# Rows of the fixed experts from the counts alone, bias sums between the units, three tiles of the last stage shared with ScalarE and GpSimd

### What is the reference?

```python
def _L1_ffn_ref(x, Wg, bg, W1, b1, W2, b2, gamma, beta):
    B, S, D, H, E, K = (2, 1024, 512, 256, 64, 2)
    EPS = 1e-05
    probs = jax.nn.softmax(x @ Wg + bg, axis=-1)
    topk_vals, topk_idx = jax.lax.top_k(probs, K)
    sparse_w = jnp.sum(jax.nn.one_hot(topk_idx, E, dtype=probs.dtype) * topk_vals[..., None], axis=-2)
    h = jax.nn.relu(jnp.einsum('bsd,edh->bseh', x, W1) + b1)
    expert_out = jnp.einsum('bseh,ehd->bsed', h, W2) + b2
    out = jnp.einsum('bse,bsed->bsd', sparse_w, expert_out) + x
    mu = out.mean(-1, keepdims=True)
    var = ((out - mu) ** 2).mean(-1, keepdims=True)
    return (out - mu) * jax.lax.rsqrt(var + EPS) * gamma + beta
```

### What was edited?

Three things change. The slots of the fixed experts are worked out first, from 12 columns of the counts, and their row numbers (6 tiles) are ready before those of the others; the remaining 88 columns of the table are built between the first units, and the weights per token (SWW) after the first two hidden rows are taken out. The bias sums, which stood beside the residual sums (three tiles of them ahead of the second last unit), are now one product each after every second unit from 13 to 27; VectorE adds the product to H, and the residual sums stand together behind the last unit. The transposes of SWW follow units 9 and 11. In the last stage, tiles 1, 3 and 5 are scaled by ScalarE and added to X by GpSimd. Tables and row numbers also move to other places of SBUF and PSUM; those lines are left out here.

```diff
@@ -78,7 +78,10 @@
-SOONER = 3
+FT = FIXED // 2
+TURN_AT = (9, 11)
+HANDED = (1, 3, 5)
+BIAS_AT = [13 + 2 * m for m in range(T)]
...
-                sp.wait_ge(*count("out_ready", 2 * (q + 1)))
+                sp.wait_ge(*count("out_ready", len([m for m in range(2 * q + 2) if m not in HANDED])))
+                sp.wait_ge(*count("rows_added", T + len([m for m in range(2 * q + 2) if m in HANDED])))
...
@@ -599,6 +607,8 @@
                 return more_units
 
             for at_ in range(U, NS + AHEAD):
+                if at_ == FT:
+                    pool.wait_ge(*count("rows_ready", 4))
                 if at_ < NS:
                     gather1(at_)
                 if at_ >= AHEAD:
@@ -618,6 +628,9 @@
                     more_units = extra_units()
             pool.wait_ge(S("more_g_in"), more_units * 16 + 16)
             pool.sem_inc(S("pool_passed"))
+            for i, m in enumerate(HANDED):
+                pool.wait_ge(*count("rows_scaled", T + i + 1))
+                pool.tensor_tensor(X[:, m, :], X[:, m, :], H[:, m, :], ALU.add).then_inc(S("rows_added"), 1)
 
 
         @block.scalar
...
-            act.wait_ge(*count("swT_ready", 1))
-            for h in range(2):
-                act.activation(SWT[:, h * 512:(h + 1) * 512], PS[0:E1, 4 + h, :], ACT.Copy).then_inc(S("swT_done"), 1)
...
@@ -907,11 +917,19 @@
                     rows_T1(at_ + 2)
                 if at_ + 1 < NS:
                     hidden_T1(at_ + 1)
+                if at_ in TURN_AT:
+                    h = TURN_AT.index(at_)
+                    act.wait_ge(*count("swT_ready", h + 1))
+                    act.activation(SWT[:, h * 512:(h + 1) * 512], PS[0:E1, 4 + at_ % 2, :], ACT.Copy
+                                   ).then_inc(S("swT_done"), 1)
                 if at_ == LOOP_AT:
                     extra_units()
             act.activation(kmax[:, 0:1], epsc[:, 0:1], ACT.Sqrt)
             for m in range(T):
                 norm_root(4, m)
+                if m in HANDED:
+                    act.wait_ge(*count("out_scale", HANDED.index(m) + 1))
+                    act.activation(H[:, m, :], H[:, m, :], ACT.Copy, scale=rs[:, m:m + 1]).then_inc(S("rows_scaled"), 1)
 
...
+                if at_ - 2 in TURN_AT:
+                    pe.wait_ge(*count("swT_done", TURN_AT.index(at_ - 2) + 1))
+                if at_ - 2 in BIAS_AT:
+                    pe.wait_ge(*count("bias_joined", BIAS_AT.index(at_ - 2) + 1))
...
+            def sum_rows(bank, columns, first):
+                for a in range(2 * T):
+                    if a % T == 0:
+                        pe.wait_ge(*count("hot_ready", first + a // T))
+                    ins = pe.matmul(PS[:, bank, 256 + columns.start:256 + columns.stop], lane_hot[:, a, :],
+                                    tile_hot[:, a, columns], start=(a == 0), stop=(a == 2 * T - 1), skip_group_check=True)
+                ins.then_inc(S("rows_summed"), 1)
+
+            sum_rows(0, slice(0, FT), 1)
             pe.wait_ge(*count("ecol_ready", 1))
             tr(7, E1, ecol[0:E1, :], 1).then_inc(S("erow_ready"), 1)
...
-            pe.wait_ge(*count("sww_ready", 1))
-            for m in range(T):
-                ins = tr(4 + m // 4, (m % 4) * P, SWW[:, m, :], E1)
-            ins.then_inc(S("swT_ready"), 1)
+
+            def turn_weights(at_):
+                h = TURN_AT.index(at_)
+                if h == 0:
+                    pe.wait_ge(*count("sww_ready", 1))
+                pe.wait_ge(*count("ey_done1", at_ + 1))
+                for m in range(4 * h, 4 * h + 4):
+                    ins = tr(4 + at_ % 2, (m % 4) * P, SWW[:, m, :], E1)
+                ins.then_inc(S("swT_ready"), 1)
 
             pe.wait_ge(*count("rows_ready", 2))
-            pe.wait_ge(*count("swT_done", 2))
-            pe.wait_ge(*count("table_ready", 3))
-            for at_ in range(2):
-                rows_T1(at_)
+            rows_T1(0)
+            pe.wait_ge(*count("placed_read", 1))
+            rows_T1(1)
             hidden1(0)
             hidden_T1(0)
-            def sum_rest(m):
-                pe.matmul(PS[:, SUM_BANK[m], :], ident[:, :], H[:, m, :], start=True, stop=False)
-                pe.matmul(PS[:, SUM_BANK[m], :], SWT[:, m * P:(m + 1) * P], B2R1[:, :], start=False, stop=False)
+            pe.wait_ge(*count("table_ready", 3))
+
+            def bias_rows(at_):
+                m = BIAS_AT.index(at_)
+                if m == 0:
+                    pe.wait_ge(*count("bias_in", 16 * 11))
+                    pe.wait_ge(*count("swT_done", 2))
+                pe.wait_ge(*count("ey_done1", at_ + 1))
+                pe.matmul(PS[:, 4 + at_ % 2, :], SWT[:, m * P:(m + 1) * P], B2R1[:, :], start=True, stop=True
+                          ).then_inc(S("bias_summed"), 1)
 
             for at_ in range(NS):
                 if at_ + 2 < NS:
                     rows_T1(at_ + 2)
-                if at_ == NS - 3:
-                    rows_out1(at_)
-                    pe.wait_ge(*count("bias_in", 16 * 11))
-                    pe.wait_ge(*count("eT_done1", NS))
-                    pe.wait_ge(*count("eh_done1", PLACE[SPLIT[-2]] + 1))
-                    for m in range(SOONER):
-                        sum_rest(m)
                 if at_ + 1 < NS:
+                    if at_ == 2:
+                        pe.wait_ge(*count("rows_ready", 4))
                     hidden1(at_ + 1)
-                if at_ != NS - 3:
-                    rows_out1(at_)
+                rows_out1(at_)
                 if at_ + 1 < NS:
                     hidden_T1(at_ + 1)
+                if at_ == 0:
+                    sum_rows(3, slice(FT, MAXT), 3)
+                if at_ in TURN_AT:
+                    turn_weights(at_)
+                if at_ in BIAS_AT:
+                    bias_rows(at_)
                 if at_ == LOOP_AT:
                     extra_units()
 
             pe.wait_ge(*count("eh_done1", NS))
             pe.wait_ge(*count("hid_done1", len(SPLIT)))
-            for m in range(SOONER, T):
+            pe.wait_ge(*count("bias_joined", T))
+            for m in range(T):
                 if m == 6:
                     pe.wait_ge(*count("ey_done1", NS - 1))
                 if m == 7:
                     pe.wait_ge(*count("ey_done1", NS))
-                sum_rest(m)
...
+            def slot_parts():
+                step(dve.tensor_copy(at_i[:, 0, :], at[:, 0, :]))
+                settle()
+                step(dve.tensor_scalar(at_i[:, 1, :], at_i[:, 0, :], C.bit_length() - 1, None, ALU.logical_shift_right))
+                settle()
+                step(dve.tensor_copy(at[:, 1, :], at_i[:, 1, :]))
+                settle()
+                step(dve.scalar_tensor_tensor(at[:, 2, :], at[:, 1, :], -float(C), at[:, 0, :], ALU.mult, ALU.add))
+                settle()
+
+            def lanes(half):
+                return dve.tensor_tensor(lane_hot[:, half, :], iota_h[:, 0:C].unsqueeze(1).to_broadcast([P, T, C]),
+                                         at[:, 2, half].unsqueeze(2).to_broadcast([P, T, C]), ALU.is_equal)
+
+            def row_numbers(sums, columns):
+                step(dve.tensor_scalar(rows[:, 0, columns], sums, 0.0, float(8 * N), ALU.is_equal, ALU.mult))
+                settle()
+                step(dve.scalar_tensor_tensor(rows[:, 1, columns], sums, -1.0, rows[:, 0, columns], ALU.add, ALU.add))
+                settle()
+                step(dve.tensor_scalar(rows[:, 2, columns], rows[:, 1, columns], float(N), float(-N), ALU.is_ge, ALU.mult))
+                dve.tensor_copy(rows_i[:, 1, columns], rows[:, 1, columns]).then_inc(S("rows_ready"), 1)
+                settle()
+                step(dve.tensor_tensor(rows[:, 0, columns], rows[:, 1, columns], rows[:, 2, columns], ALU.add))
+                settle()
+                dve.tensor_copy(rows_i[:, 0, columns], rows[:, 0, columns]).then_inc(S("rows_ready"), 1)
+
             dve.wait_ge(*count("ranked", 1))
             room = PS[:, 3, E1:2 * E1]
+            placed = PS[:, 1, :].rearrange("p (t e) -> p t e", t=T)
+            wide = lambda row: row.unsqueeze(1).to_broadcast([P, T, E1])
+
+            step(dve.tensor_tensor(fix_over, placed[:, :, 0:FIXED], fix_room.unsqueeze(1).to_broadcast([P, T, FIXED]), ALU.is_ge))
+            step(dve.tensor_scalar(fix_at, placed[:, :, 0:FIXED], float(C), None, ALU.add))
+            settle()
+            step(dve.scalar_tensor_tensor(fix_at, fix_over, float(4 * N), fix_at, ALU.mult, ALU.add))
+            settle()
+            for c, o in enumerate((O1, O2)):
+                step(dve.tensor_tensor(fix_sel[:, c * T:(c + 1) * T, :], fix_at, o[:, :, 0:FIXED], ALU.mult))
+            settle()
+            step(dve.tensor_reduce(at[:, 0, :], fix_sel, AX_X, ALU.add))
+            settle()
+            slot_parts()
+            fix_hot = tile_hot[:, :, 0:FT]
+            step(dve.tensor_tensor(fix_hot, iota_h[:, 1:FT + 1].unsqueeze(1).to_broadcast([P, 2 * T, FT]),
```

(113 more changed lines are left out.)

### What does the profiler show before the change?

One profiled execution on the slowest core, in us unless ns is written; L12 is line 12 of the kernel. 1 busy time (PEld: TensorE's weight loads), 2 busy tenths in 40 slices (PEclk: granted clock), 3 DMA queues, 4 the chain that ended last, 5 costly groups with the idle time before them and its releaser, 6 DMA issues.

```text
span 879.3 us, 12395 instructions
## 1 busy us (share of the span) xinstructions
PE 738.7 (84%) x3738; PEld 473.9 (54%) x3741; DVE 415.6 (47%) x895; ACT 282.0 (32%) x717; POOL 173.7 (20%) x169
## 2 busy tenths in 40 slices
PE   4799996999989589869899999999259897796795
PEld 3333443877774244664387788788235564453232
DVE  6587886405676811256255784433832111111127
ACT  3687875116432121102213443202013232221110
POOL 1012212000040443444000000000034544242100
PEclk9899997999998889858899999999559998998898
DMA  8600000000019269670010010002968999999534
GB/s 268 201 0 0 1 0 1 0 1 1 1 64 367 96 197 370 182 258 0 4 46 2 1 49 1 1 0 104 396 230 332 405 407 403 401 356 408 219 116 178
DMA packets 51157, 133.35 MB, mean 152 GB/s; under 512 B 9467, under 2 KB 10379, under 8 KB 51105
## 3 DMA queue, kind: packets, MB, share of 16 engines
q1 hardware_dynamic: 43984, 120.06, 36.3%
q0 software_dynamic: 7120, 12.61, 5.1%
HBM read 120.31 MB, written 20.97 MB: 161 GB/s over the span
## 4 chain that ended last, share of the span: by engine, by line
PE 66%; DVE 14%; DMA 10%; SPq 4%; issue 3%; ACT 2%; POOL 0%; ACTq 0%; DVEq 0%; POOLq 0%
PE PS L954 14%; PE PS L986 5%; PE PS L921 5%; PE PS L1044 4%; PE PS L1378 4%; PE PS L1046 4%; DMA CT<-in_L_ffn_W_dram 4%; PE PS L1312 3%; PE PS L1056 3%; PE PS L1367 3%; PE PS L1178 3%; DMA W<-in_L_ffn_W_dram 2%; PE PS L1075 2%; PE PS L1077 2%; SPq L429 2%
## 5 line engine op out<-in xcount | busy, mean ns | idle before, releaser
L563 POOL DMA_INDIRECT XN<-tok_scratch,rows_i x31 | 32.1, 1036 | 242.5 <-DVE rows_i L2027 224.4
L1641 DVE TENSOR_SCALAR XN<-iota_h,edge_c 128x1024 f16 x156 | 66.9, 490 | 20.9 <-PE PS L1046 16.6
L921 PE MATMUL PS<-ident,XN 128*128 128x128 f32 x274 | 48.9, 312 | 28.1 <-DVE XN L1538 21.7
L921 PEld LDWEIGHTS PS<-ident,XN 128*128 128x128 f32 x274 | 39.0, 192 | 55.2 <-issue 43.8
L1044 PE MATMUL PS<-XN,B 128*128 x156 | 60.6, 389 | 7.4 <-ACT B L686 4.2
L1046 PE MATMUL PS<-XN,B 128*128 x156 | 60.6, 388 | 0.0
L1843 DVE COPY B<-PS 128x512 f32<-128x512 f32 x31 | 21.4, 692 | 76.1 <-PE PS L1367 50.4
L571 POOL DMA_INDIRECT chosen_scratch<-B,rows_i x31 | 31.2, 1007 | 99.2 <-DVE B L1843 64.4
L627 ACT ACTIVATE sd<-mv,epsc 128x1 f32<-128x1 f32 x40 | 11.6, 292 | 122.1 <-DVE mv L1523 91.4
L1836 DVE COPY XN<-PS 128x256 f32<-128x256 f32 x19 | 8.1, 425 | 85.6 <-PE PS L1312 85.6
L505 POOL TENSOR_TENSOR X<-X,BC 128x512 f32<-128x512 f32 x16 | 22.4, 1403 | 122.5 <-DVE XN L1538 115.0
(11 more groups left out here) (379 smaller groups left out, 1655.5 us busy)
## 6 DMA issues: line engine op xcount, KB each, us to landing
later<-in_L_ffn_W_dram SPq DMA_DIRECT2D x48, 512.0 KB, 10.2
W<-in_L_ffn_W_dram SPq DMA_DIRECT2D x42, 512.0 KB, 13.9
CT<-in_L_ffn_W_dram SPq DMA_DIRECT2D x40, 512.0 KB, 15.2
later<-in_L_ffn_w_dram SPq DMA_DIRECT2D x20, 512.0 KB, 8.3
W<-in_L_ffn_w_dram SPq DMA_DIRECT2D x12, 512.0 KB, 11.4
CT<-chosen_scratch SPq DMA_DIRECT2D x8, 512.0 KB, 7.5
W<-in_L_mix_w_qkv_dram SPq DMA_DIRECT2D x3, 1024.0 KB, 12.2
X<-in_x_dram SPq DMA_DIRECT2D x4, 512.0 KB, 5.3
```

The costliest lines, as they stand in the source:

```text
L563: pool.indirect_dma_start(G1[u], None, toks[1], bass.IndirectOffsetOnAxis(ap=rows_i[:, 0, c:c + 1], axis=0), bounds_check=N - 1, oob_is_er ...
L921: return pe.transpose(PS[0:w, bank, c0:c0 + rows], in_, ident[0:rows, 0:rows])
L1641: ins = dve.tensor_scalar(onehot_s[:, ds((v & 1) * 4 + j, 1), :], iota_h[:, :], edge_c[:, 0, ds(group * 4 + j, 1)], None, ALU.is_equal)
```

### How long did it take before?

| what | before |
|---|---|
| median of 3 runs | 879.29 us (876.18 to 879.73) |
| the profiled execution | 881.02 us, span 879.3 us |
| busy share of the span | PE 84%, DVE 47%, ACT 32%, POOL 20% |
| chain that ended last, by engine | PE 66%, DVE 14%, DMA 10% |
| small VectorE steps on the slot numbers, 625.7 to 627.4 | 0.20 to 0.30 us each |
| last matmul of the last unit ends | 843.3 us |
| last tile's final step (VectorE) starts | 875.28 us |

### What was expected?

The prediction took three stretches to set the end: the way to the expert units, the sums between two late units, and VectorE's last stage. It summed 879.3 - 9 - 6 - 2 + 2 = 864 us, range 858 to 871.

### What happened to the run time?

The edit saved 1.2% of the run time.

The changed kernel takes 868.37 us (median of 4 runs, 865.47 to 870.78) against 879.51 us (4 runs, 876.18 to 880.24): ratio 0.9881, 95% interval 0.985 to 0.9912, so 10.5 us less by the ratio. The prediction said 864 us with a range of 858 to 871.

A forecast was written before the change was run, and what follows sets the result against it.

The forecast's parts named there:

- the first term: Way to the expert units: early row numbers of the fixed experts end unit 0 and move the stream 9 us earlier.
- the 4 us of weights: Between the first units: VectorE's work on weights before unit 0 is taken out, so unit 0 ends near 653.
- The step on the bias sums: Near the end: three tiles' sums between two units, from 828.41 to 834.73, go and save 6 us.
- The 2 us charged for their new places: Units 13 to 27: eight bias products and their waits for VectorE cost 2 us, as TensorE idles behind loads there.
- The step on the last stage: Last stage on VectorE: three tiles lose the final 0.75 us step, about 2 us, if GpSimd's additions do not slow VectorE.
- The strongest way to slower: TensorE stalls about 2 us at ten places, the weight queue runs dry, 19 us return: 881 us; chance of slower 0.03.

The follow-up runs named there:

- output rows first: The changed kernel with the third last unit's output rows ahead of the second last unit's hidden rows, as before; 862.11 us, ratio 0.9836 to the kernel before.
- late stream: The changed kernel, but loads reusing the buffers of units 0 and 1 wait for unit 2's output rows; 870.52 us, ratio 0.994 to the kernel before.

### Why was the prediction right on the first term and too large on the other two?

The forecast was 864 us, made of 9 us for the early rows of the fixed experts, 6 us for three bias sums that leave a gap between two units, less 2 us for their new places, and 2 us for the shorter last stage. Measured were 868.37 us against 879.51, a ratio of 0.9881 (10.5 us less).

**The main cause is the early start of the weight stream.** With the early rows alone (bias sums and last stage as before) the kernel took 0.9898 of the time before (866.52 us against 876.05 beside it), 9.0 us less by the ratio. In its trace the first load that reuses a buffer goes out 26.5 us after the ranks are placed, before 36.7, and the weight queue runs out at 188.8 instead of 198.6. The queue needs 162 to 165 us from that first load, in every kernel that was run, so what delays its start delays its end. The reverse shows it too: with the loads held back until unit 2 had its output rows, and all else as changed, the queue ran out at 199.1 again, unit 6 (the first with streamed weights) waited 7.74 us for them, and the time rose by 5.2 us. Of the 9.7 us by which its first load went out later, 6.4 us were left when the last weights landed and 5.0 us when the last unit ended; why the stream made up 3.3 us on the way stays open.

One detail of this step was wrong without harm to its size: the buffers are not freed when VectorE takes the unit out of PSUM, but when TensorE has made the output rows. So the 4 us of weights that VectorE works off ahead of unit 0 (it takes it out at 650.46) did not delay the first load (649.39), and the start moved by 10.2 us, not 9.

**The step on the bias sums left out what the change does to the order of the last units.** It said that three bias sums (6.3 us of products with the residual's) leave the chain between two units, so 6 us are won, less 2 us for the places where the bias products now stand. With the sums moved the second last unit's hidden rows do start 4.2 to 5.0 us earlier after the ranks than with the early rows alone (194.1 to 194.9 against 199.1). The sums had covered little of the wait for the last weights: in the kernel before these landed 0.5 us after the first sum began (828.87 against 828.34), with the early rows alone 1.1 us after (813.43 against 812.37). What had covered this wait were the third last unit's output rows, and the change puts them behind the second last unit's hidden rows; the forecast has no term for that.

In the changed kernel TensorE stands idle for 2.83 us ahead of these hidden rows. Meanwhile the granted clock falls to 0.50 (1.2 GHz), it is at 1.00 (2.4 GHz) again from 824 us on, and the hidden rows take 3.64 us instead of 1.93. Then come the output rows at 3.19 us. From the hidden rows to the end of the last unit it is 12.7 us, before 8.6 (834.66 to 843.29): 4.0 us are given back in this trace, 2.6 to 2.8 us in those of the three other kernels with this order. With only the output rows put ahead of the wait the stretch fell to 8.8 us and the kernel to 0.9836 of the time before, another 4.0 us; the intervals of the two overlap, and the trace carries this reading. So in the old order the moved sums bring 5.0 us where the second last unit's hidden rows start and 4.8 us at the last unit's end (202.9 against 207.7), near the forecast's 6 less 2. As the change has them they bring 1.0 us by the runs (0.9887 with all but the last stage against 0.9898 for the rows alone, well inside their intervals) and 0.2 to 2.3 us at the last unit's end in the traces. The 2 us charged for their new places were too much, as far as the last weights show it: these land at 193.9 to 194.7 with them and the early rows, at 193.8 with the early rows alone.

**The step on the last stage failed altogether.** It said that three tiles lose a final step of 0.75 us, so 2 us are won unless GpSimd slows VectorE. With the last stage put back the ratio is 0.9887, the changed kernel's 0.9881, and from the second tile's statistics to the end of the span it is 20.5 and 20.7 us. VectorE's stretch did shrink by 1.2 us (17.36 to 16.14 from the second tile's statistics to its last step), not 2.25, because each next tile's final step takes 0.95 us while GpSimd adds, and the handed tile waits a little longer for its scale. The Trainium skill (SBUF — State Buffer, "Who interferes with whom") states that a VectorE instruction with two SBUF inputs contends with a GpSimd instruction that reads SBUF; the trace agrees, with 0.95 us for the step that reads H and X, and 0.75 us for the step that reads its tile from PSUM beside the same addition, as for the step on H and X when GpSimd is idle (859.47). The remaining gain went at the end: the span ends 4.6 us after VectorE's last step where it was 3.3, because GpSimd's DRAIN at the program's end, which starts with its last addition, ends only at 864.57, 1.3 us after SyncE is done with the last store. With the last handed tile put back on VectorE it was 3.3 again, and 0.9 us of the stage were won (19.8 us from the second tile's statistics to the end against 20.7).

The strongest way to slower, stalls at ten places that starve the weight queue, did not come: in each place TensorE waits at most 0.8 us for VectorE (4.9 us ahead of the eight bias products, 1.2 us ahead of the two turns), and the queue lasts 3 us longer at most.

### What carries over to other kernels?

Where a stream of loads is saturated for most of the time, look for what lets its first load go, and move that; here 10.2 us earlier at that point were worth 9 us at the end. Before taking work out of a gap between two units, see which piece of it covers a wait, and keep that piece ahead of the wait: here the output rows did and the sums did not. A tail shared among engines is only as short as the engine that ends last, with its own end of the program, so the helper should get early tiles, not the late ones.

### What did the runs show of the hardware that was not expected?

GpSimd's last addition ended 7.6 us ahead of the end of the span in the three kernels that hand it three tiles (857.21 of 864.8 as changed, 854.70 of 862.3 with the output rows first, 865.93 of 873.5 with the late stream). What fills this time is a DRAIN of GpSimd at the end of the program. In all seven traces it ends 7.34 to 7.36 us after GpSimd's last addition or scatter. In the kernels without handed tiles it is over early (839.20 of 864.8 with the last stage put back) and hidden behind VectorE's last stage. With two tiles its last addition came 5.0 us earlier, the DRAIN was over at 859.54, and the tail behind VectorE fell from 4.6 to 3.3 us. So a late GpSimd instruction can set the end, although the store that needs it goes out at once (857.28) and another follows it.

The contention of VectorE and GpSimd seems to have cost less than a full block. The Trainium skill (SBUF — State Buffer, "Summary: rules for kernel authors") says that the second one blocks until the first finishes. Here VectorE's step started at 847.75, GpSimd's addition ran from 846.88 for 1.27 us, so 0.40 us were left of it, and the step took 0.20 us more. Spans on GpSimd are rough in the profile, so this is no more than a hint.

The second gather of tokens landed in 6.47 us while the weight queue was full (1.03 in the stretch from 630 to 640 us), no slower than the 6.92 us of the first gather before, at the end of that queue.
